# Stage borders, middle stage and expert tail of a fused Toeplitz mixer and soft mixture of experts, reordered

### Which function is being tuned?

```python
# x: (16, 256, 128), float32
def mixer(x):                                   # 16 batches of 256 tokens
    u = silu(x @ u_w + u_b); v = silu(x @ v_w + v_b)            # 384 channels
    coefs = relu(srms(mlp(positions))) @ out_w + out_b
    a = concatenate([zero, coefs[1:] * decay, zero])
    tv = irfft(rfft(a, 2 * n) * rfft(v, 2 * n))[:n]             # a causal Toeplitz product
    return (u * tv) @ o_w + o_b
def soft_experts(x):
    q = broadcast(slot_query)                                    # 16 slots
    o = q + mha(q, x, x, d_Wq, d_bq, d_Wk, d_bk, d_Wv, d_bv, d_Wo, d_bo)   # 16 heads of 8
    h = layernorm(o) * e_ln_g + e_ln_b                           # one expert for each slot
    y = (silu(h @ e_W1 + e_b1) * silu(h @ e_Wg + e_bg)) @ e_W2 + e_b2
    o = o + y
    return mha(x, o, o, c_Wq, c_bq, c_Wk, c_bk, c_Wv, c_bv, c_Wo, c_bo)
x = layernorm(x + mixer(x))
out = layernorm(x + soft_experts(x))
```

### Which lines change?

- Start: the scores of the slot queries (`slot_scores`) move from ahead of the coefficient transforms into the first step of the first stage. On ScalarE the split of the weights `vu_hi` and the load of its second half come later in the program.
- First border: scores and exponentials of the first batch stand before the output projection of the last batch, VectorE finds the first batch's maximum ahead of its unfolding, and the last batch's transposes come between the third and fourth steps of the middle stage. Tokens are read back through four buffers.
- Slot norm in halves: each half has its own bank, statistics and root. Two query pairs instead of three are made ahead of the experts.
- Keys and values are each made in two matmuls instead of four. The key bias is no longer added by a matmul: eight VectorE operations a piece add it and apply the mask, and the pieces are of 2, 6, 4 and 4 batches. The masked values are made by eight ScalarE activations instead of one activation and two GpSimd products.
- The row biases of the output projection and of the tail are one matmul over both halves instead of two. The residual in the tail is one as well.

```diff
...
-EARLY_B = 4
-EARLY_Q = 3
-TAIL_Q = 4
+KEYS = (0, 2, 8, 12, 16)
+EARLY_Q = 2
...
+ROW_BANKS = (1, 5)
...
+def queries_of(t):
+    return {0: (3,), 1: (4, 5), 2: (6,), 3: (7,)}.get(t, ())
 def query_bank(n):
-    return 5 if n % 2 == 0 else 7
+    return {0: 3, 1: 7, 2: 7, 3: 5, 4: 7, 5: 5, 6: 7, 7: 6}[n]
...
+        def token_tile(t):
+            return (tokens_in, x_sb)[t % 4 // 2][:, t % 2, :]
+        def token_load(t):
+            k = t // 4
+            return (l_tokens[t % 2], 16 * (k + 1)) if t % 4 < 2 else (l_x[t % 2], 16 * (PAIRS + k + 1))
...
+            def tokens(t):
+                if t >= 4:
+                    sp.wait_ge(d_zps, t - 3)
+                elif t >= 2:
+                    sp.wait_ge(s_res, B + t - 3)
+                sp.wait_ge(st_x1[t % 2], 16 * (t // 2 + 1))
+                sp.dma_start(token_tile(t), x1_out[t:t + 1, :, :].rearrange("a p n -> p (a n)")
+                             ).then_inc(token_load(t)[0], 16)
...
+            steps(sp, step, 4, 2, 0, B + 2, between)
+            tokens(3)
...
+            for t in range(4, B):
+                tokens(t)
...
+            def both(row):
+                return row_parts[:, row:row + D].unsqueeze(1).to_broadcast([P, 2, D])
...
-            pe.wait_ge(s_dqb, 1)
-            blocks = dq_blocks[:, :, :].rearrange("p h s -> p (h s)")
-            mm(bank[4][:, 0:HS], slot("d_WkT"), blocks, start=True, stop=True)
-            for c in range(2):
-                last = mm(bank[4][:, HS + c:HS + c + 1], blocks[:, c * P:(c + 1) * P], slot("d_bk"),
-                          start=True, stop=True)
-            last.then_inc(s_dA, 1)
+            def slot_scores():
+                blocks = dq_blocks[:, :, :].rearrange("p h s -> p (h s)")
+                pe.wait_ge(s_dqb, 1)
+                pe.wait_ge(s_prod, 3)
+                mm(bank[6][:, 0:HS], slot("d_WkT"), blocks, start=True, stop=True)
+                for c in range(2):
+                    last = mm(bank[6][:, HS + c:HS + c + 1], blocks[:, c * P:(c + 1) * P], slot("d_bk"),
+                              start=True, stop=True)
+                last.then_inc(s_dA, 1)
             pe.wait_ge(s_coef, 1)
             pe.wait_ge(l_t, 16)
-            pe.wait_ge(s_v, 1)
             for part in range(2):
                 for q in range(NQ):
                     if part == 1 and q == 0:
-                        pe.wait_ge(s_prep, 1)
+                        pe.wait_ge(s_dqT, 1)
+                    if part == 1 and q == 1:
+                        pe.wait_ge(s_v, 1)
...
+                    if isinstance(t, int) and t == 0:
+                        slot_scores()
+                if isinstance(t, int) and t == B:
+                    dispatch(0, 0, lambda k: k >= 0)
                 if has(-1):
-                    pe.wait_ge(s_g, t)
                     if has(1):
                         pe.wait_ge(s_v, 2 * t + 3)
                     wait(pe, s_res, t - 1)
+                    mm(bank[0][:, 0:2 * D].rearrange("p (h d) -> p h d", h=2), ones_bf[:, :], both(ROW_O), start=True,
+                       stop=False)
+                    pe.wait_ge(s_g, t)
                     for h in range(2):
                         o = bank[0][:, h * D:(h + 1) * D]
                         for c in range(NC):
-                            mm(o, g_sb[:, c, h, :], main("o_w")[:, c * D:(c + 1) * D], start=(c == 0), stop=False)
-                        final = mm(o, ones_bf[:, :], row_parts[:, ROW_O:ROW_O + D], start=False, stop=True)
+                            final = mm(o, g_sb[:, c, h, :], main("o_w")[:, c * D:(c + 1) * D], start=False,
+                                       stop=(h == 1 and c == NC - 1))
...
+                    if isinstance(t, int) and t == B - 1:
+                        pe.wait_ge(s_prod, 4 * B)
+                        scores(0, 0)
...
+            steps(pe, step, 4, 2, 0, B + 1, between)
+            for t in range(2, B + 1):
+                if t == 3:
+                    step((B + 1) // 2, (B + 1) % 2, lambda k: k == -2)
+                if t == 4:
+                    pe.wait_ge(s_res, B)
+                    mm(bank[0][:, 0:1], slot("d_Wo"), slot("d_bv"), start=True, stop=True).then_inc(e_pe, 1)
+                dispatch(t // 2, t % 2, lambda k: 0 <= t + k < B)
...
-                mm(bank[1][:, c * D:(c + 1) * D], slot_all[:, c * half:(c + 1) * half, :].rearrange("p s b -> p (s b)"),
-                   ident, start=(c == 0), stop=False)
-            pe.wait_ge(d_o, 1)
+                mm(bank[ROW_BANKS[c]][:, 0:D], slot_all[:, c * half:(c + 1) * half, :].rearrange("p s b -> p (s b)"),
+                   ident, start=True, stop=False)
             for c in range(2):
-                mm(bank[1][:, c * D:(c + 1) * D], dOT[:, c * half:(c + 1) * half, :].rearrange("p s b -> p (s b)"),
-                   slot("d_Wo"), start=False, stop=(c == 1)).then_inc(e_pe, 1)
+                pe.wait_ge(d_o, c + 1)
+                mm(bank[ROW_BANKS[c]][:, 0:D], dOT[:, c * half:(c + 1) * half, :].rearrange("p s b -> p (s b)"),
+                   slot("d_Wo"), start=False, stop=True).then_inc(e_pe, 1)
+            for n in range(EARLY_Q):
+                queries(n, query_bank(n))
+            for c in range(2):
+                pe.wait_ge(e_xn, c + 1)
+                if c == 1:
+                    pe.wait_ge(c_q, EARLY_Q)
+                nc.tensor.transpose(bank[6 + c][:, 0:P], exn[:, c, :], ident).then_inc(e_pe, 1)
             mm(bank[0][:, 0:S * B], slot("d_Wo"), dOT[:, :, :].rearrange("p s b -> p (s b)"), start=True,
                stop=True).then_inc(e_pe, 1)
-            queries(0, 2)
-            queries(1, 3)
-            pe.wait_ge(c_q, 1)
-            queries(2, 2)
-            for c in range(2):
-                pe.wait_ge(e_xn, c + 1)
-                nc.tensor.transpose(bank[6 + c][:, 0:P], exn[:, c, :], ident).then_inc(e_pe, 1)
-            pe.wait_ge(c_q, EARLY_Q)
             for p in range(2):
...
+            def keys_of(k):
+                pe.wait_ge(e_o2, 2 * k + 2)
+                mm(bank[6][:, k * 2 * EG * B:(k + 1) * 2 * EG * B], slot("c_Wk"), pair(k), start=(k == 0),
+                   stop=(k == 1)).then_inc(e_pe, 1)
+            def values_of(k):
+                mm(bank[5][:, k * 2 * EG * B:(k + 1) * 2 * EG * B], slot("c_Wv"), pair(k), start=(k == 0),
+                   stop=(k == 1)).then_inc(e_pe, 1)
+            def pair(k):
+                return eo2[:, k * 2 * EG:(k + 1) * 2 * EG, :].rearrange("p s b -> p (s b)")
...
-            mm(bank[6][:, 0:S * B], ident, slot("c_bk").to_broadcast([P, S * B]), start=True, stop=False)
             turn(1)
-            keys_and_values(0)
             down(3)
             turn(2)
-            keys_and_values(1)
+            pe.wait_ge(e_ugT, GROUPS)
+            keys_of(0)
             turn(3)
-            keys_and_values(2)
-            keys_and_values(3)
-            pe.wait_ge(e_ugT, GROUPS)
+            values_of(0)
+            keys_of(1)
+            values_of(1)
             queries(EARLY_Q, query_bank(EARLY_Q))
             def combine(j, p, has):
                 t = 2 * j + p
                 if has(0):
-                    if t % EARLY_B == 0:
-                        pe.wait_ge(c_kb, t // EARLY_B + 1)
+                    if t in KEYS:
+                        pe.wait_ge(c_kb, KEYS.index(t) + 1)
                     wait(pe, c_sub, t)
                     pe.wait_ge(c_q, t // 2 + 1)
                     for h in range(2):
...
+                    whole = bank[out_bank(t - 3)][:, 0:2 * D]
+                    mm(whole, ident, x1_in[:, pc, :], start=True, stop=False)
+                    mm(whole.rearrange("p (h d) -> p h d", h=2), ones_bf[:, :], both(ROW_C), start=False, stop=False)
+                    pe.wait_ge(c_pT, t - 2)
+                    pe.wait_ge(c_vo, t - 2)
                     for h in range(2):
-                        o = bank[out_bank(t - 3)][:, h * D:(h + 1) * D]
-                        mm(o, ident, x1_in[:, pc, h * D:(h + 1) * D], start=True, stop=False)
-                        mm(o, ones_bf[:, :], row_parts[:, ROW_C:ROW_C + D], start=False, stop=False)
-                        if h == 0:
-                            pe.wait_ge(c_pT, t - 2)
-                            pe.wait_ge(c_vo, t - 2)
                         for c in range(2):
-                            final = mm(o, cPT[:, pc, c, h * P:(h + 1) * P], vo[:, pc, c, :], start=False, stop=(c == 1))
+                            final = mm(whole[:, h * D:(h + 1) * D], cPT[:, pc, c, h * P:(h + 1) * P], vo[:, pc, c, :],
+                                       start=False, stop=(h == 1 and c == 1))
...
-            act.wait_ge(e_pe, pe_at["v 3"])
-            nc.scalar.activation(cvT[:, :, :], bank[5][:, 0:S * B].rearrange("p (s b) -> p b s", b=B), ACT.Identity,
-                                 bias=slot("c_bv")).then_inc(c_v, 1)
+            act.wait_ge(e_pe, pe_at["v 1"])
+            act.wait_ge(c_vb, 1)
```

(125 more changed lines are left out.)

64 lines of the change are left out of this document (27 added, 37 removed).

### Where does the old version spend its time?

How to read it: one execution, slowest core, us unless ns; L and a number is a source line. 1 busy time by engine, 2 the same in 40 slices (tenths; PEclk the granted TensorE clock), 3 DMA queues, 4 the chain that set the end, 5 groups by cost and what they waited for, 6 DMA issues and landing times. The chain is left out here.

```text
span 297.0 us, 7161 instructions
## 1 busy us (share of the span) xinstructions
PE 279.4 (94%) x2205; PEld 245.2 (83%) x2205; DVE 234.6 (79%) x601; ACT 162.6 (55%) x391; POOL 172.8 (58%) x234
## 2 busy tenths in 40 slices
PE   8898999999999999999999877999999989999992
PEld 7677999999999999999998766887736768898971
DVE  4769999999999999998998555676476598898851
ACT  2445445556545556455555464767156355766753
POOL 3346788888888889888898420000000345776763
PEclk9999999999999999999999999999999999999998
DMA  6885042344432544333432002552000001323221
GB/s 205 172 269 201 2 148 77 132 159 142 144 94 109 150 144 138 118 100 135 141 133 65 18 20 89 178 192 91 20 0 2 2 0 38 99 83 88 91 88 53
DMA packets 19884, 30.68 MB, mean 103 GB/s; under 512 B 2579, under 2 KB 16278, under 8 KB 19862
## 3 DMA queue, kind: packets, MB, share of 16 engines
q1 hardware_dynamic: 19142, 29.55, 31.7%
q10 hardware_dynamic: 720, 0.85, 0.8%
HBM read 26.19 MB, written 4.20 MB: 102 GB/s over the span
## 5 line engine op out<-in xcount | busy, mean ns | idle before, releaser
L1395 DVE TENSOR_TENSOR shared<-psum,A_i 128x384 f32<-128x384 f32 x64 | 32.6, 550 | 3.5 <-PE psum L591 2.8
L1186 POOL TENSOR_TENSOR shared<-shared 128x768 f32<-128x768 f32 x16 | 29.4, 1838 | 8.7 <-DVE shared L1395 8.7
L1180 POOL TENSOR_TENSOR shared<-shared 128x768 f32<-128x768 f32 x16 | 29.5, 1845 | 5.7 <-DVE shared L1348 5.0
L1395 DVE TENSOR_TENSOR shared<-psum,A_r 128x384 f32<-128x384 f32 x64 | 31.2, 550 | 0.3
L1188 POOL TENSOR_TENSOR shared<-shared 128x768 f32<-128x768 f32 x16 | 29.2, 1822 | 0.2
L656 PE MATMUL psum<-dft_i_sb,shared 128*128 128x128 f32 x192 | 25.4, 282 | 2.0 <-ACT shared L1010 1.3
L645 PE MATMUL psum<-main_sb,shared 128*128 128x128 f32 x192 | 25.8, 279 | 1.1 <-POOL shared L1180 1.1
L656 PEld LDWEIGHTS psum<-dft_i_sb,shared 128*128 128x128 f32 x192 | 22.6, 191 | 3.7 <-issue 2.3
L645 PEld LDWEIGHTS psum<-main_sb,shared 128*128 128x128 f32 x192 | 24.0, 191 | 1.7 <-POOL shared L1180 1.5
L1216 POOL TENSOR_TENSOR shared<-shared,crec 128x512 f32<-128x512 f32 x16 | 16.9, 1058 | 13.9 <-DVE crec L1550 13.8
L1010 ACT ACTIVATE shared<-psum,main_sb 128x256 f32<-128x256 f32 x48 | 19.2, 472 | 10.5 <-PE psum L634 10.5
(11 more groups left out here) (213 smaller groups left out, 816.9 us busy)
## 6 DMA issues: line engine op xcount, KB each, us to landing
exp_sb<-experts SPq DMA_DIRECT2D x16, 768.0 KB, 4.3
x_sb<-x SPq DMA_DIRECT2D x16, 128.0 KB, 2.0
x_scratch<-x_sb SPq DMA_DIRECT2D x16, 128.0 KB, 1.7
tokens_in<-x_scratch SPq DMA_DIRECT2D x16, 128.0 KB, 2.0
x_sb<-x_scratch SPq DMA_DIRECT2D x16, 128.0 KB, 2.1
out<-shared SPq DMA_DIRECT2D x16, 128.0 KB, 1.7
xT_sb<-xT SPq DMA_DIRECT2D x14, 128.0 KB, 2.2
shared<-bias SPq DMA_DIRECT2D x4, 256.0 KB, 2.6
```

Of the source, the lines that this page charges most:

```text
L1180: tt(g_sb[:, :, :, :].rearrange("p c h n -> p c (h n)"), y_sb[:, :, :, :].rearrange("p c h n -> p c (h n)"), u_sb[:, pb, :, :], ALU.mult). ...
L1186: tt(Y_r[:, :, :], rr[:, :, :], ii[:, :, :], ALU.subtract).then_inc(s_Y, 1)
L1395: last = tt(o[:, q, :], bank[b + q][:, 0:CH], a[:, q, :], ALU.mult)
```

### How fast was the old version?

| | before |
|---|---|
| median of 3 runs | 298.49 us |
| profiled execution, its own time | 299.08 us |
| its span | 297.0 us |
| granted TensorE clock, mean | 0.996 |
| TensorE busy | 279.4 us (94%) |
| TensorE weight loads busy | 245.2 us (83%) |
| VectorE busy | 234.6 us (79%) |
| ScalarE busy | 162.6 us (55%) |
| GpSimd busy | 172.8 us (58%) |

### Faster or slower?

The edit saved 0.64% of the run time.

The changed kernel took 296.81 us, median of 21 runs, against 299.80 us for the kernel before in 21 runs beside it. The ratio is 0.9936 with a 95% interval of 0.9912 to 0.9960: faster by 0.64%, about 1.9 us. The ratios leave out runs over 1.5% above the fastest of their kernel, the medians do not (without those runs they are 296.81 and 298.66 us here). The profiled pair, 299.08 and 296.01 us, lies 3.1 us apart, more than the 1.9 us of the medians: the trace of before has a wait of 1.71 us for a token load that two other traces of the same border code do not have.

The account below looks back on a forecast made before the run. TensorE, busy for 94% of the span, was taken as the bound, with gains only where it stands still. Sum: 298.5 - 0.6 - 3.6 - 0.8 - 1.0 + 3.3 = 295.8; likeliest 295.4 us with some key work hidden, range 291.5 to 299.5.

Parts of the forecast that it names:

- the entry to the tail: Last stage's start: eight small VectorE operations per key piece and eight value copies cost 3.7 us, net 3.3 us slower.
- the expert matmuls' earlier start: Entry to the experts: two early query pairs instead of three and the norm in halves gain 0.8 us.
- the value copies hide: Entry to the tail: ScalarE's one 0.47 us copy of the values becomes eight, mostly hidden behind the key work.
- The border: Border to the middle stage: 3.6 us gained of 4.4 us of TensorE waits for gate product, normalised tokens and token load.
- The merged biases: Bias by one matmul: fewer weight loads and starts save 0.03 us in each of 32 steps, 1.0 us.
- The start: Ahead of the coefficient transforms: moving the slot scores into a later gap gains an estimated 0.6 us.
- The later keys and the missing bias matmul: Entry to the tail: later start of keys and removed bias matmul give 0.4 us back.

### Why was the prediction right in direction and wrong in size?

The prediction had 295.4 us, 3.1 us or 1.0% faster than the 298.49 us of before. The measured gain is 0.64% (0.40 to 0.88), about 1.9 us. The direction was right, and so was the account's form: gains up to the keys, a loss in the entry to the tail, the last stage, where the tokens of each batch attend to the slots. The sizes were not. The two profiled executions (299.08 and 296.01 us) lie 3.1 us apart, the forecast's very number, and that is luck: the trace of before has the token wait told below. Without it the traces differ by about 1.1 us, with it by 2.9, and the measured 1.9 lies between.

**The main cause of the small outcome** is the new way to make the keys. Up to the first keys the changed kernel is 6.5 us ahead of the kernel before in the traces; at the maximum of the fourth tail step it is 1.9 us ahead. (A tail step takes one batch, and its maximum is VectorE's first operation on the scores.) The masked keys are now made by eight narrow VectorE operations a piece, where one product made a piece before, and VectorE took 8.3 us for the four pieces instead of 2.6. With the keys made by one masked product a piece again, the changed kernel took 294.34 us instead of 297.36, and with keys and values as before 292.01 us, 5.3 us less than with both new. The new keys alone, put into the kernel before, made it 1.4% slower (0.3 to 2.5%), 4.2 us; in the traces of these two 3.2 us.

**The step that failed: the cost of the entry to the tail.** I priced a small operation with scalars from memory at 0.16 to 0.24 us for 32 to 96 elements and four pieces at 5.1 to 7.7 us, from a pair of 128 elements in 0.73 us, and set 3.7 us of cost, the middle of that less 2.7 us. In the trace eight of them took 1.84, 2.37 and 2.02 us for 32, 96 and 64 elements, that is 0.23, 0.30 and 0.25 us each and 8.3 us in all against 2.6: 5.6 us more, above my upper bound of 5.0. The pair that I had read already said 0.36 us for 128 elements; at the 1 ns an element that the three sizes show, 0.24 us of it does not shrink. I then let part of it hide. Little did: between the first scores and the fourth maximum VectorE worked 4.5 us more on keys and the stretch grew by 3.8 us, with 0.9 us more ahead of the first scores, so 4.7 us in all. VectorE was busy for 10.00 of the 10 us from 232 to 242 us, against 7.33 before. The page "VectorE: DVE Perf Modes" of the Trainium skill, section "The TRN2 errata", gives VectorE's time for an operand in PSUM as a fixed number of cycles plus the elements divided by the factor of its mode. The trace agrees with that form: 64 elements more (32 to 96) cost 0.07 us, the fixed part 0.20 us.

**Left out of the prediction: the query order.** With only two early query pairs, TensorE waits 1.19 us in the fifth tail step until ScalarE has copied the last pair. The step from the fifth to the sixth maximum takes 4.19 us instead of 3.06, and still does with keys and values as before; with the old query order it was 3.06 us even with the new keys. No run changed the query order alone. The cost of 1.1 us stands against the 0.8 us that I gave to the expert matmuls' earlier start by fewer early pairs (1.1 us in the traces).

**Right: the value copies hide.** I had the eight ScalarE copies mostly hidden behind the keys. With the values as before and the new keys kept the kernel took 296.63 us, no different from 296.81 or 297.36. But they hide only because something longer stands beside them. With the keys put back, TensorE waited 2.33 us for them, and putting the values back as well gave 2.3 us. So the keys set the cost, and the copies came to light only behind them.

**The border: read from one execution.** I counted 3.6 of 4.4 us of waits. The new border order alone gave 2.8 us (1.7 to 3.9). A wait of 1.71 us for a token load stood in the profile of before; two other traces of the same border code do not have it (their waits for such loads sum to 0.3 and 0.4 us, those of before to 2.1). I had it wait for a buffer, and that was misread: batch 0 had left the buffer at 174.2 us, but SyncE's program issued the load only when the last store of the first stage had landed. That store took 3.5 us to land in the trace of before and 1.7 us in the two others. Why it took longer is open. Without that wait the border gains 1.6 us, with it 3.4 us: of the 2.7 us of waits on gate and tokens most came back as waits on ScalarE's exponentials (1.28 and 1.22 us).

**The merged biases: right in kind, wrong in place and size.** I gave 0.03 us to each of 32 steps, 1.0 us, an estimate that no row stood behind. In the main loop the step stayed at 9.1 us: TensorE shows no idle time there, and all the same fewer weight loads bought nothing; what paces that loop was not tested. In the tail the step fell from 3.06 to 2.94 us, and the last stretch from 16.0 to 14.9 us. By the order of the statements this is because one residual matmul for both halves now runs ahead of the wait for ScalarE; no run split it. That is 2.5 us in the traces, and 3.9 us (2.5 to 5.2) by the times of that edit alone.

**The small gains were larger than I said.** The start gave 1.2 us (0.6 forecast): the slot scores' matmuls, 0.8 us in all, went into a wait of TensorE that had been 1.34 us long. Another 0.35 us is no work of the change: the first 34 matmuls took 3.46 us in this execution and 3.81 us in that of before. Over all traces with an undelayed start the first forward transform stood at 19.45 to 19.94 us with the new start and at 20.54 to 21.05 us with the old. The later keys and the missing bias matmul gave 0.8 us between first expert matmul and first keys (0.4 forecast).

**A cost that comes in some executions.** The new keys leave TensorE short of work. In one execution that had them it was busy for 4.25 of 8 us, and then its granted clock was 0.50, 1.2 GHz instead of 2.4; the next step took 5.78 us instead of 4.12. The page "TensorE: Matmul & The Clock Gate" of the Trainium skill, Part 1, says that the array stands at 1.2 GHz after it has idled. The trace with the keys put back agrees (0.05 us of work in 2 us, then 0.73 and 0.50); in this execution TensorE had worked for half of the stretch. The times show what it is worth: 19 executions of the changed kernel with a mean granted clock of 0.994 to 0.996 took 296.0 to 297.3 us, and 10 with 0.983 to 0.991 took 297.7 to 299.2 us. Of the kernel before one in 24 was that low (0.988, 301.2 us). So about 2 us in a third of the executions go with the lower clock; it is small in the median, where most have the higher one.

### What carries over to other kernels?

Do not split one wide masked product into eight narrow operations to save a bias matmul of 0.6 us on an engine whose chain the next stage waits for: here each narrow VectorE operation cost 0.2 us plus 1 ns an element. When two engines work side by side towards the same wait, undo both to see the cost, since the shorter one shows only after the longer one is gone (0 us with the keys in place, 2.3 us without them). Before a wait in one profile is counted as a gain, look whether it has a fixed cause: a wait of 1.7 us for a load was absent in two other executions of the same border code, in which a store ahead of it landed 1.8 us sooner.

### What did the runs show of the hardware that I had not expected?

A pause of TensorE in the middle of the kernel can cost more than its length. After a wait of 2.33 us in one run the granted clock was 0.73 and then 0.50 in the next two windows of 2 us, and eight score matmuls took 1.23 us instead of 0.72. In the changed kernel's second profile a wait of 1.47 us had no such effect, and its granted clock stayed at 1.00.

The first execution of the changed kernel ran at half pace from the start: its matmuls took about twice as long up to the coefficient transforms (the record of the granted clock has 1.00 there, so this is read from the durations alone), and the first forward transform started at 26.80 us instead of 19.45, which is all of that execution's extra time. What sets this off is open. TensorE had stood for 0.80 us for the identity matrix:

```profile
5.61 0.64 PE L554 MATMUL psum<-const_sb,shared 128*64 128x128 f32 x2 [0.80 <-DMA const_sb<-w_const]
```

But the profiled execution with the values alone as before had no such wait (the same matmuls followed the 34 before them at once, at 4.60 us), and it too ran at half pace, with its first forward transform at 26.93 us.
